# Third layer norm applied by GpSimd instead of ScalarE in the second attention pass

## The diff under test

For all tiles but the last, the norm of the third FFN (128 x 2048, float32 in, bf16 out) leaves ScalarE's step h = 6 and is issued by GpSimd as one `tensor_scalar` at h = 7 of the same slot, after GpSimd's masks of head 5 and its load of the attention output. ScalarE still computes `rstd` and `nmr`. The last tile stays as it was: left half on ScalarE, right half on VectorE.

```diff
@@ act_ln3
     if j >= 1:
         e.wait_ge(S.x3_mm, 2 * j)
-    w = D if j < R.NQ - 1 else 1024
-    e.activation(K.x3[:, 0:w], K.xu[j % 2][:, 0:w], AF.Identity, bias=K.nmr[:, 0:1],
+    e.activation(K.x3[:, 0:1024], K.xu[j % 2][:, 0:1024], AF.Identity, bias=K.nmr[:, 0:1],
                  scale=K.rstd[L % 2][:, 0:1]).then_inc(S.x3_ap, 1)
@@ act_phase_b2
             if h == 6 and o2:
                 act_nm3(e, K, R, i - 2)
-                act_ln3(e, K, R, i - 2)
+                if i - 2 == R.NQ - 1:
+                    act_ln3(e, K, R, i - 2)
@@ ahead of pool_phase_b2
+def pool_ln3(e, K, R, j):
+
+    S = K.S
+    L = 2 * R.NT + j
+    e.wait_ge(S.ln_nm, j + 1)
+    if j >= 1:
+        e.wait_ge(S.x3_mm, 2 * j)
+    e.tensor_scalar(K.x3[:], K.xu[j % 2][:], K.rstd[L % 2][:, 0:1], K.nmr[:, 0:1],
+                    ALU.mult, ALU.add).then_inc(S.x3_ap, 1)
@@ pool_phase_b2
             if h == 7 and 1 <= i < R.NQ:
                 pool_oT(e, K, R, i)
+            if h == 7 and 0 <= i - 2 < R.NQ - 1:
+                pool_ln3(e, K, R, i - 2)
             if h % 2 == 0 and 0 <= i - 4 < R.NQ and i != R.NQ + 2:
                 pool_st_y(e, K, R, i - 4, h // 2)
```

## The computation

```python
x = x + 0.5 * _L0_ffn_ref(_layernorm(x), gate_w, lora_A, lora_B)
x = x + _L0_attn_ref(_layernorm(x), wq, wk, wv, wo)      # 16 heads of 128, window 1024, rotary
x = x + 0.5 * _L0_ffn_ref(_layernorm(x), gate_w, lora_A, lora_B)

def _layernorm(x, eps=1e-5):
    m = mean(x); v = var(x)                               # over the last axis, 2048
    return (x - m) / sqrt(v + eps)

def _L0_ffn_ref(x, gate_w, lora_A, lora_B):               # 8 experts of rank 16, top 2
    probs = softmax(x @ gate_w.T)
    w, sel = top_k(probs, 2); w = w / sum(w)
    h = einsum('td,erd->ter', x, lora_A)
    return einsum('ter,te,eor->to', h, combine(w, sel), lora_B) * 2.0
```

## The kernel as it stood

| | |
|---|---|
| time, median of 3 runs | 1548.15 us (1546.65 to 1629.76) |
| profiled execution | 1539.08 us |
| its span, slowest core (core 0, role 0) | 1537.5 us |
| spans of the 8 cores | 1537.5, 1513.3, 1524.4, 1521.8, 1532.2, 1521.5, 1532.4, 1516.8 us |
| granted TensorE clock of core 0 | 0.967 |
| busy share, core 0 | PE 91%, PEld 57%, DVE 61%, ACT 43%, POOL 26% |
| chain that ended last, by engine | PE 68%, DMA 9%, issue 7%, ACT 6%, DVE 6%, POOL 0% |

### Its profile

The page is one execution under the profiler, slowest core; times in us unless marked ns, Lnnn a source line. Parts: engine busy times, 40 slices in busy tenths (PEclk is TensorE's granted clock), DMA queues, the critical chain, the costliest instruction groups (busy, mean ns, idle before and its releaser), DMA issues.

```text
span 1537.5 us, 38207 instructions; the slowest of 8 cores (1513.3 to 1537.5 us)
## 1 busy us (share of the span) xinstructions
PE 1402.4 (91%) x12404; PEld 876.1 (57%) x12404; DVE 942.3 (61%) x1870; ACT 658.1 (43%) x1427; POOL 393.8 (26%) x773
## 2 busy tenths in 40 slices
PE   3789996999999899999999999969989999999994
PEld 2444443444444444799999999844545555555552
DVE  5742534664665541366778888854657777777753
ACT  2332111222212114345565565574656656556541
POOL 6010001122122112111114454450111343333321
PEclk8799998999999999999999999979999999999996
DMA  9999446999999569579999999996999999999862
GB/s 196 188 198 192 124 120 151 181 183 181 171 192 156 150 170 333 180 134 159 184 175 171 193 187 173 194 290 152 172 177 215 200 212 195 194 199 206 181 145 85
DMA packets 455049, 279.05 MB, mean 181 GB/s; under 512 B 378640, under 2 KB 410640, under 8 KB 452544
## 3 DMA queue, kind: packets, MB, share of 16 engines
q1 hardware_dynamic: 398672, 161.07, 55.5%
q0 software_dynamic: 53296, 112.82, 32.1%
q10 hardware_dynamic: 2880, 2.62, 0.6%
HBM read 156.52 MB, written 65.60 MB: 144 GB/s over the span
## 4 chain that ended last, share of the span: by engine, by line
PE 68%; DMA 9%; issue 7%; ACT 6%; DVE 6%; SPq 3%; ACTq 0%; DVEq 0%; POOL 0%; POOLq 0%
PE ps_all L631 27%; PE ps_all L737 15%; PE ps_all L900 9%; PE ps_all L827 6%; PE ps_all L791 5%; DMA work<-work 4%; SPq L2010 2%; DMA kT_s<-work 2%; ACT work L1648 2%; PE ps_all L564 2%; DVE stat L1011 2%; DMA xu<-x_ext 1%; ACT work L1564 1%; PE ps_all L934 1%; ACT work L1596 1%
## 5 line engine op out<-in xcount | busy, mean ns | idle before, releaser
L631 PE MATMUL ps_all<-w,work 128*128 128x512 bf16 x2304 | 517.5, 383 | 2.1 <-DMA work<-work 1.1
L631 PEld LDWEIGHTS ps_all<-w,work 128*128 128x128 bf16 x2304 | 225.6, 99 | 273.2 <-issue 13.2
L1264 DVE TENSOR_REDUCE nm<-ps_all 128x1 f32<-128x1024 f32 (+7 forms) x288 | 292.7, 1017 | 123.1 <-PE ps_all L802 105.1
L1564 ACT ACTIVATE work<-ps_all,nm 128x1024 bf16<-128x1024 f32 (+7 forms) x226 | 216.7, 959 | 182.3 <-DVE nm L1264 167.3
L900 PE MATMUL ps_all<-w,work 128*128 128x512 bf16 x1152 | 282.3, 383 | 12.9 <-DVE work L1120 7.1
L737 PE MATMUL ps_all<-work,w 128*128 128x128 bf16 x4608 | 279.6, 219 | 3.4 <-ACT work L1554 1.8
L737 PEld LDWEIGHTS ps_all<-work,w 128*128 128x128 bf16 x4608 | 263.0, 98 | 11.7 <-issue 4.1
L900 PEld LDWEIGHTS ps_all<-w,work 128*128 128x128 bf16 x1152 | 106.2, 98 | 120.9 <-issue 22.1
L1011 DVE BATCH_NORM_STATS2 stat<-xu 128x6 f32<-128x512 f32 x192 | 128.6, 689 | 52.6 <-DMA xu<-x_ext 38.3
L791 PE MATMUL ps_all<-w,work 128*128 128x512 bf16 (+3 forms) x520 | 138.7, 345 | 16.8 <-ACT work L1648 13.9
L1857 POOL TENSOR_TENSOR work<-work,mwt_sb 128x128 bf16<-128x128 bf16 x160 | 71.3, 445 | 280.3 <-DMA work<-work 229.1
(11 more groups left out here) (107 smaller groups left out, 1490.9 us busy)
## 6 DMA issues: line engine op xcount, KB each, us to landing
tab<-x_ext SPq DMA_DIRECT2D x72, 256.0 KB, 4.3
y<-work POOLq DMA_DIRECT2D x72, 256.0 KB, 4.3
xu<-x_ext SPq DMA_DIRECT2D x15, 1024.0 KB, 7.9
xu<-wq SPq DMA_DIRECT2D x13, 1024.0 KB, 8.1
work<-unT_s SPq DMA_DIRECT2D x18, 512.0 KB, 5.0
w<-kT_s POOLq DMA_DIRECT2D x36, 256.0 KB, 5.5
w<-v_s POOLq DMA_DIRECT2D x36, 256.0 KB, 4.4
w<-wv POOLq DMA_DIRECT2D x16, 512.0 KB, 35.6
```

The costliest lines, as they stand in the source:

```text
L631: i = e.matmul(K.bank(kv_bank(r)), K.unT[t % G][:, c * 128:(c + 1) * 128], K.w(w, qd, c), start=(c == 0), stop=(c == NCH - 1))
L1264: e.reduce_max(K.nm[:, n % 4:n % 4 + 1], reg[:, 0:128 * len(kv)], axis=AX, negate=True).then_inc(S.a_max, 1)
L1564: e.activation(p[:, 0:w], K.ps[:, (n % 2) * 1024:(n % 2) * 1024 + w], AF.Exp, bias=K.nm[:, n % 4:n % 4 + 1], accum_out=K.sums[:, n % 16:n ...
```

## Forecast, written ahead of the run

The prediction took TensorE to bound the second pass, with role 0 cores setting the end. Stalls of 17 x 2.2 us less 17 x 0.1 us of ScalarE relief gave about 36 us more: 1584 us, range 1561 to 1612.

## Timing with the edit

Run time went up by 1.5%.

| | before | after |
|---|---|---|
| time, median | 1549.31 us (4 runs) | 1571.58 us (4 runs) |
| ratio | | 1.015, 95% interval 1.0124 to 1.0177 |
| profiled execution | 1539.08 us | 1569.95 us |
| spans of the even cores (role 0) | 1537.5, 1524.4, 1532.2, 1532.4 us | 1558.3, 1566.2, 1568.4, 1561.1 us |
| granted TensorE clock, even cores | 0.967, 0.973, 0.972, 0.967 | 0.965, 0.966, 0.962, 0.965 |

The change made the kernel slower, by 1.2% to 1.8% or 19 to 27 us. Every ratio in this document compares fast runs alone, while the medians also hold slow runs, in which the cores of a die show a lower granted clock (one of the four before, at 1629.76 us). The experiments further down were compared with 25 runs of the kernel before, whose median is 1551.17 us.

What follows compares the result with a forecast made beforehand.

Steps and rivals of the forecast that it cites:

- The direction and the place of the loss: Second pass, slot ends: TensorE's transposes wait for GpSimd's norm, 2.2 us a slot, making the kernel slower.
- little of the stall would be won back: After the transposes: TensorE takes instructions in order, and the copy and next scores hang behind the stall; no size given.
- ScalarE's relief: Second pass, role 0 cores: 17 operations of 2.09 us leave ScalarE, giving back only some 0.1 us a slot.
- The case in which it would not be slower: GpSimd needs hardly over 2 us, transposes wait under 1 us, freed ScalarE repays that plus 0.5 us a slot; near 1540 us.
- the norm's length on GpSimd: GpSimd's norm at each slot's end: estimated 3.5 us, between about 2.09 us and an upper bound of 7.1 us.
- the forecast stall of 2.2 us a slot: TensorE's transposes: the norm ends at about 1420.05, against 1417.85 when TensorE wants it.
- GpSimd's free time: At a slot's end GpSimd is free for the norm at about 1416.55, 2 us later than ScalarE began.
- The most likely class: Whole kernel's time: slower by over 2%, chance 0.62; within 2% had 0.35, faster by over 2% 0.03.

## Review

### Why the time came out as it did, and where the prediction was right and wrong

**The main cause.** TensorE takes its instructions in order and stands still in front of the transposes of the normed tile until the norm is done. GpSimd makes the norm in 2.05 us, no slower than ScalarE's 2.09 us, but starts it late: the norm stands in GpSimd's program behind the wait for the DMA transposes of head 5, behind the masks made of them, and behind a load. On core 0 it starts 2.16 us (0.25 to 4.45) after its inputs are there, and TensorE waits 20.8 us for it in 13 of 17 slots. (The span of that core also grew by 20.8 us, but that the two are equal is chance: the growth is made up of several terms.) That the order is the cause is shown: with only the norm moved ahead of that wait, the masks and the load, GpSimd's work being the same, the wait fell to 0.2 us and the kernel took 1544.26 us against 1551.17 us in 25 runs of the kernel before (ratio 0.9961), while the change as made has a ratio of 1.015.

**The direction and the place of the loss were right.** The prediction said that TensorE would stall at the transposes behind GpSimd, that little of the stall would be won back, that ScalarE's relief would give little, and that the time would grow. It had GpSimd start the norm 2.2 us after its inputs, and the measured mean is 2.16 us. It named 1584 us with a range of 1561 to 1612 us; 1571.58 us was measured. The case in which it would not be slower, a norm of hardly more than 2 us and a relief of 0.5 us a slot over its cost, was half met, in the norm's length alone.

**The step that failed: the norm's length on GpSimd.** The forecast put it at 3.5 us, from a mask of 128 elements at 0.445 us scaled and cut down by judgement; it measured 2.05 us. The norm's durations on GpSimd with 512 and with 2048 columns tell why the scaling misled. 512 columns took 0.768 us and 2048 took 2.047 us, so a column costs (2.047 - 0.768) / 1536 = 0.83 ns, and 0.34 us are fixed. Most of a mask's 0.445 us is thus of the kind that does not grow with the width, if the mask is like the norm in that. The Trainium skill, "GPSIMD Engine Reference", section 3.1 "Elementwise — side-by-side cycle accounting", has 1.03 cycles an element for bodies of at most two operations, at 1.2 GHz; by that rule a column would cost 0.86 ns (an estimate), and the trace, at 0.83 ns, agrees within 4%. The same section's figure of some 1.8 cycles an element, 768 ns for 512 elements, fits the short norm's 768 ns, but would make 3.07 us of 2048 columns (an estimate), and 2.05 us were measured.

With 2.05 us in place of 3.5 the forecast stall of 2.2 us a slot would have been 0.75 us, the sum 17 x 0.75 less 17 x 0.1, 11 us, and the time 1559 us. That would have been too low and outside the stated range. So it was partly luck that the measured time lies inside: the norm was put at too long a time, and costs were left out that made up for part of it.

**What made up for part of it.** The measured stall on core 0 was 20.8 / 17 = 1.22 us a slot, more than 0.75. Of the difference 0.26 us pass between the norm's end and the first transpose (1236.56 to 1236.82), which the sum left out. The rest, 0.2 us, is put down here to the spread, which no run took alone: the prediction read GpSimd's free time off one slot, in which head 5's transposes had landed 0.85 us after the norm's inputs (the two lines below, of core 0 before the change). In others they land up to 3.9 us after them, and a stall can't be negative, so early slots don't balance late ones. The second cost left out is the clock. After the waits of 2.79, 3.46 and 3.88 us TensorE's matmuls ran at half speed for a while: behind the one of 3.46 us the granted clock was 0.50 over 3.15 us, and five matmuls took 2.34 us instead of 1.24.

```profile
1414.07 0.29 ACT L1627 ACTIVATE nmr<-mv,rstd 128x1 f32<-128x1 f32 x1
...
1415.21 0.42 POOL L1857 TENSOR_TENSOR work<-work,mwt_sb 128x128 bf16<-128x128 bf16 x1 [0.47 <-DMA work<-work]
```

**The sum.** Forecast: 17 times 2.2 less 17 times 0.1, 36 us. Measured, in the mean of the four even cores: 16.0 us of waits for GpSimd between the first and the last transposes, and 3.2 us more busy time of TensorE. Against that its other waits are 2.8 us shorter and 1.0 us is in smaller gaps. The stretch grew by 15.4 us. The shorter waits are 0.17 us for each of the 16 norms, where the forecast had 0.1; the run with ScalarE's norm cut to 128 columns took 4.4 us off the same stretch, 0.28 us a norm. With the first wait, 1.6 us in the mean, the change accounts for 17 us, and the measured growth of the whole kernel is 19 to 27 us. The few microseconds between are not settled. The profiled executions differ by more, but there 4.0 us of the growth are a wait for DMA ahead of the first norm, 3.1 us before and 7.1 us after, and it is as long (6.0 to 8.4 us) in all four other runs, three of which lose nothing; another 8.1 us lie ahead of the second pass, where no instruction was changed. The most likely class, slower by over 2%, was given 0.62; the measured 1.5% is in the class below it, because of the norm's length.

**What the other runs settle.** More work on GpSimd costs nothing measurable here: with the same norm made a second time by GpSimd and thrown away, the time was 1551.94 us against 1551.17 us (ratio 1.0012, 0.9982 to 1.0042). Relieving ScalarE is worth little: with its norm cut from 2.09 to 0.49 us and the rest left out the time was 1548.48 us (ratio 0.9987, 0.9954 to 1.002). With GpSimd's norm made twice and the second releasing TensorE, the kernel took 1606.27 us (ratio 1.0374). The stretch between the first and the last transposes was 37.4 us longer than with the change as made: 27.9 us are longer waits for GpSimd, and 12.1 us are busy time at a lower granted clock (0.94 to 0.96 against 0.98 to 0.99). So a norm that comes late is paid twice, in the wait and in slower matmuls behind the long waits.

### What to carry to other kernels

When an operation moves to a less busy engine, look first at what stands ahead of it in that engine's program and at the waits of that work, and only then at its duration: an idle engine that waits for a DMA in order is not free. Put the moved operation where its inputs arrive and ahead of waits that have slack of their own; here moving it ahead of one wait for transposes, with the masks and the load behind it, turned a loss of 1.5% into a gain of 0.1% to 0.7%. Read the delay over all slots, not off one, since only the late ones count. And when TensorE has to stand for some microseconds, compare its busy time too: the clock granted afterwards may be lower.

### What the runs showed of the hardware

A `tensor_scalar` with two operations and per-partition operands, float32 in and bf16 out, takes GpSimd 2.05 us for 128 x 2048 and 0.77 us for 128 x 512. ScalarE's activation of the same 128 x 2048 takes 2.09 us, and VectorE's `tensor_scalar` of that shape in phase A 1.35 us. GpSimd was expected to need 3.5 us, and is as fast as ScalarE. TensorE's eight transposes and the five matmuls behind them ran at 0.50 of the clock after a wait of 3.46 us, and at 1.00 after waits of up to 1.91 us; with GpSimd's norm made twice a wait of 3.42 us was followed by full speed, so the length of the wait alone does not settle it.

VectorE was not slowed by it either. Its additions into `xu` took a median of 677 ns before and after the change, and its statistics 694 ns in both; these lines are of core 0 after the change:

```profile
L1319 DVE TENSOR_TENSOR xu<-tab,ps_all x72: 675/677/689, 1050.3 to 1527.6; 128x512 f32<-128x512 f32 x72
```
```profile
L1011 DVE BATCH_NORM_STATS2 stat<-xu x192: 674/694/696, 6.3 to 1528.4; 128x6 f32<-128x512 f32 x192
```
